# Down weights of a mixture-of-experts feed-forward transferred in two parts

## What was changed

The down weights are transferred in two parts, of 5 chunks (units 0 to 2) and 4 chunks (units 3 and 4). Each has its semaphore. In the first half, units 0 to 2 wait for the first, units 3 and 4 for the second.

```diff
+DOWNS_FIRST = 3
-        s_first, s_sel, s_downs, s_rows, s_late, s_out = (
-            sem(n) for n in ("s_first", "s_sel", "s_downs", "s_rows", "s_late", "s_out"))
+        s_first, s_sel, s_rows, s_late, s_out = (
+            sem(n) for n in ("s_first", "s_sel", "s_rows", "s_late", "s_out"))
+        s_downs = sems("s_downs", 2)
...
-                if k == 0:
-                    wait(s_downs, 16)
+                if n == 0:
+                    wait(s_downs[u >= DOWNS_FIRST], 16)
                 wait(*hid_when(n, u))
...
             sp.dma_start(packs["selectors"][:], t["selectors"]).then_inc(s_sel, 16)
-            sp.dma_start(packs["downs"][:], t["downs"]).then_inc(s_downs, 16)
+            split = (UNITS[DOWNS_FIRST - 1][-1] + 1) * D
+            for part, cols in enumerate((slice(0, split), slice(split, NCH * D))):
+                sp.dma_start(packs["downs"][:, cols], t["downs"][:, cols]).then_inc(s_downs[part], 16)
             sp.dma_start(packs["late"][:], t["late"]).then_inc(s_late, 16)
```

## The computation

```python
def ffn(x):                                   # 16 experts, top 2, plus a shared one
    scores = softmax(x @ Wg.T)
    wk, idx = top_k(scores, 2)
    cw = sum(one_hot(idx, 16) * wk[..., None], axis=1)
    h = gated_mlp_act(einsum('td,edh->teh', x, W1))        # u * silu(g)
    return einsum('te,teh,ehd->td', cw, h, W2) + gated_mlp_act(x @ Ws1) @ Ws2
x = x + 0.5 * ffn(layernorm(x))
x = x + attention(layernorm(x))               # 16 heads of 8, causal
x = x + 0.5 * ffn(layernorm(x))
```

## Baseline

| | |
|---|---|
| median of 3 runs | 106.72 us (106.51 to 111.84) |
| profiled execution | 107.95 us, span 106.2 us on its slowest core |
| spans of cores 0 to 7 | 106.2, 104.0, 105.1, 104.6, 103.8, 104.7, 104.2, 103.9 us |
| granted TensorE clock, cores 0 to 7 | 1.0, but for cores 2 and 3 with 0.994 |
| TensorE busy, core 0 | 98.0 us (92% of the span) |
| share of the chain that ended last, core 0 | PE 69%, DMA 12% (all of it the down weights), DVE 7% |
| transfer of the down weights | issued at 5.14 us on core 0 |
| first down product, cores 0, 1, 2, 3, 5, 6 | 17.5, 15.4, 16.0, 15.4, 16.0, 15.4 us |

### Profiler output for the unedited kernel

The page is one execution under the profiler, slowest core; times in us unless marked ns, Lnnn a source line. Parts: engine busy times, 40 slices in busy tenths (PEclk is TensorE's granted clock), DMA queues, the critical chain, the costliest instruction groups (busy, mean ns, idle before and its releaser), DMA issues.

```text
span 106.2 us, 3123 instructions; the slowest of 8 cores (103.8 to 106.2 us)
## 1 busy us (share of the span) xinstructions
PE 98.0 (92%) x1226; PEld 79.9 (75%) x1226; DVE 75.7 (71%) x206; ACT 65.7 (62%) x125; POOL 46.1 (43%) x93
## 2 busy tenths in 40 slices
PE   5989973999999999989989999999999999999991
PEld 2367953999999975776757575756785999999990
DVE  5556399554848579999999979788723573776951
ACT  5165961796590271696666895978998932696200
POOL 7514751459799121232723444271458483220000
PEclk9999999999999999999999999999999999999999
DMA  2899998400000000000000000000000000000101
GB/s 66 165 218 280 317 162 182 99 9 0 0 3 6 0 0 6 3 0 6 0 0 6 0 6 0 6 0 3 0 6 0 0 6 0 0 0 0 49 6 49
DMA packets 2558, 4.42 MB, mean 42 GB/s; under 512 B 368, under 2 KB 1520, under 8 KB 2416
## 3 DMA queue, kind: packets, MB, share of 16 engines
q1 hardware_dynamic: 2544, 4.22, 16.9%
HBM read 3.96 MB, written 0.26 MB: 40 GB/s over the span
## 4 chain that ended last, share of the span: by engine, by line
PE 69%; DMA 12%; DVE 7%; ACT 4%; SPq 4%; issue 2%; POOL 0%; POOLq 0%
PE ps L351 19%; PE ps L383 15%; DMA c_downs<-in_downs 12%; PE ps L570 9%; PE ps L459 4%; DVE neg_max L1380 4%; PE ps L508 4%; PE ps L342 3%; PE ps L394 3%; PE ps L608 2%; PE ps L469 2%; PE ps L580 2%; ACT probs_a L1067 1%; PE ps L321 1%; PE ps L311 1%
## 5 line engine op out<-in xcount | busy, mean ns | idle before, releaser
L351 PE MATMUL ps<-xf_parts,up_parts 128*128 128x256 f32 x216 | 30.3, 289 | 0.2 <-POOL up_parts L842 0.2
L351 PEld LDWEIGHTS ps<-xf_parts,up_parts 128*128 128x128 f32 x216 | 27.0, 189 | 0.8 <-POOL up_parts L842 0.7
L383 PE MATMUL ps<-c_downs,hid 128*128 128x128 f32 x144 | 18.1, 275 | 1.8 <-DMA c_downs<-in_downs 1.8
L383 PEld LDWEIGHTS ps<-c_downs,hid 128*128 128x128 f32 x144 | 17.1, 192 | 2.1 <-DVE product L1305 2.0
L1380 DVE TENSOR_REDUCE neg_max<-ps 128x2 f32<-128x768 f32 (+1 forms) x16 | 16.7, 1085 | 1.5 <-PE ps L469 1.3
L852 POOL TENSOR_TENSOR hid<-product,spread 128x512 f32<-128x512 f32 x10 | 12.7, 1284 | 10.3 <-ACT spread L1033 10.0
L1067 ACT ACTIVATE probs_b<-ps 128x1024 f32<-128x1024 f32 (+1 forms) x16 | 14.1, 921 | 2.6 <-PE ps L508 2.5
L1305 DVE TENSOR_TENSOR product<-ps,act 128x512 f32<-128x512 f32 x16 | 10.8, 686 | 3.0 <-PE ps L351 2.7
L1041 ACT ACTIVATE act<-ps 128x512 f32<-128x512 f32 (+1 forms) x20 | 10.6, 561 | 1.7 <-PE ps L351 1.6
L459 PE MATMUL ps<-stacked 32*128 32x256 f32 (+1 forms) x96 | 9.4, 315 | 1.0 <-DVE neg_max L1380 0.3
L508 PE MATMUL ps<-q_less,stacked 32*128 32x256 f32 (+1 forms) x96 | 9.4, 305 | 0.4
(11 more groups left out here) (116 smaller groups left out, 174.0 us busy)
## 6 DMA issues: line engine op xcount, KB each, us to landing
c_rows<-in_rows SPq DMA_DIRECT2D x1, 1026.0 KB, 16.4
probs_b<-in_w_up SPq DMA_DIRECT2D x4, 256.0 KB, 5.5
c_downs<-in_downs SPq DMA_DIRECT2D x1, 576.0 KB, 12.3
c_late<-in_late SPq DMA_DIRECT2D x1, 512.0 KB, 14.0
c_selectors<-in_selectors SPq DMA_DIRECT2D x1, 320.0 KB, 9.4
x_all<-in_x SPq DMA_DIRECT2D x2, 128.0 KB, 5.0
probs_b<-in_w_up SPq DMA_DIRECT2D x1, 128.0 KB, 3.7
out<-x_all SPq DMA_DIRECT2D x1, 128.0 KB, 1.9
```

The costliest lines, as they stand in the source:

```text
L351: last = mm(bank[:, i * HALF:(i + 1) * HALF], up_parts[a][:, ch, side, :], xf_parts[n][:, b, :], start=(e == 0), stop=(e == len(UP_TERMS) ...
L383: last = mm(out, hid[:, k % HID_SLOTS, j * HALF + i * P:j * HALF + (i + 1) * P], c["w_down"][:, UNITS[u][j], :], start=first, stop=(u == N ...
```

## On the chip

Faster: a run takes 0.74% less time than it did.

The kernel with the change took 106.45 us (median of 14 runs, 105.95 to 116.46); the kernel before took 107.41 us (14 runs, the three of the first table among them, 106.36 to 112.67). The ratio is 0.9926, with a 95% interval of 0.9899 to 0.9953.

The account below looks back on a forecast made before the run. The prediction took core 0's TensorE to be held by the down-weight transfer. Removing 256 KB, about 1.3 us, took its span from 106.2 to near 104.9 us; it forecast 105.6 us without showing that sum, range 104.9 to 106.8.

Parts of the forecast that it names:

- the wait of core 0 for the down weights: Before core 0's first down product, TensorE sat idle 1.8 us until the down weights landed, 12.3 us after issue.
- the last 256 KB: The down weights outside the first 320 KB, no longer awaited before the first product; worth about 1.3 us.
- The added issue of 0.43 us: One more transfer issue on the sync queue, behind the first part; claimed to cost nothing.
- the later wait for the second part: At the fourth down unit, behind 20 products of 0.275 us; a landing near 18 us should cost nothing.
- later stages keep the gain: After the down products, waits for VectorE or ScalarE may take part of the earlier start, but most should stay.
- a gain of 1.3 us on the slowest core: Core 0's span, 106.2 us, was to end near 104.9 us through the earlier first down product.
- the wait left over: Before core 0's first down product, about 0.4 us remains, the first part landing near 16.1 us instead of 17.4.
- the 195 GB/s of the stretch of the wait: Rate of core 0's transfers while it waits, used to price 256 KB at about 1.3 us if parts arrive in order.
- The rival of the prediction: Shared transfer engines: first part no earlier than the whole, further issue delaying it up to 0.4 us; 107.1 us, no chance given.

## Review

### Why the prediction was right in its mechanism and wrong in its size

**The main cause.** The first down product waited for 576 KB of which it needs 64 KB and the first three units together 320 KB. On a core whose transfer was slow this held TensorE for up to 1.8 us (core 0 of the profiled execution; 0.4 us on core 2, 0.7 us on core 5, nothing on the other five). With the change no core waits in either of its two profiled executions, and the kernel takes 0.9926 of the time before (0.9899 to 0.9953). With the two transfers kept but both awaited at the start, it is 1.0038 (0.9998 to 1.0078): the gain is the wait alone. The weights come late because 1.5 MB of transfers issued behind them cost them time: with these held back they landed at most 9.3 us after their issue, where it had been up to 12.3, and the ratio was 0.9921.

**Right: the direction, and where the time lay.** The forecast named the wait of core 0 for the down weights as what made it the last core, and said that the last 256 KB need not be awaited. Core 0's first down product moved from 17.5 to 15.7 us, its last from 36.8 to 34.9 us. Part of that is luck: in the profiled execution with the change both parts were on core 0 by 15.9 us. The split shows on core 2, where the second part landed at 16.6 us and the first down product ran at 15.2, and in the kernel that awaits both parts, whose core 2 waited 1.7 us.

**Right: nothing new binds.** The added issue of 0.43 us and the later wait for the second part were put at no cost. In the profiled execution with the change no core shows a wait for the second part, which landed at most 11.0 us after its issue at 5.6 us.

**Right: later stages keep the gain.** Core 0 began its down products 1.8 us earlier and its span fell by 1.9 us, from 106.2 to 104.3.

**Wrong: the base that the gain was taken from.** This is the step that failed. The forecast summed a gain of 1.3 us on the slowest core of one profiled execution, and its 105.6 us lies 1.1 us under the median of 106.72 us, which came from other executions; why 1.1 and not 1.3 it does not say. The measured gain is 0.8 us. The wait of 1.8 us belonged to the profiled execution, which took 107.95 us, slower than any of 17 undisturbed executions measured later (106.64 to 107.87). An execution of 106.72 us has little of that wait in it: at 1.67 to 1.85 us from span to time, its slowest core spans about 104.95 us (an estimate), where the slowest core of an execution with the change spans 104.5 us in the mean of nine. The sum should have stayed with one execution: the forecast put core 0 at 104.9 us after the change, and with the 1.75 us that lay between span and time in that profile this is 106.65 us. By the same reckoning 105.6 us meant a slowest core of 103.85 us, the span of a middling core without the wait and not that of the slowest of eight. The undisturbed executions with the change took 105.95 to 106.88 us, 106.25 us in the mean. Over the 17 undisturbed executions of before the slowest core spanned 105.6 us in the mean, not 106.2; with the change, measured beside them, it spanned 104.8 us.

**Wrong: the time of the last 256 KB, and the wait left over.** The forecast turned the last 256 KB into 1.3 us by the 195 GB/s of the stretch of the wait, so that 0.4 us of 1.8 would remain. In the kernel that awaits both parts, on the core with late weights, the second part landed 1.9 us after the first (15.3 and 17.2 us), and the core's transfers moved 152 GB/s between the two. TensorE was ready at about 15.65 us, so the first part was in time: awaited alone, it would have cost nothing. On a late core the change is thus worth its whole wait, up to 1.8 us and more than was said, as far as this one late core shows. Over the executions it is worth less, 0.8 us, since the slowest core of most executions is less late than core 0 was in the profile.

**The rival of the prediction,** that packets of all transfers share the engines and the first part lands no earlier than the whole, giving 107.1 us, was half right. The packs behind do delay the down weights: with them held back these landed after 8.1 to 9.3 us instead of 8.3 to 12.3, and that alone brought 0.9921 (0.9885 to 0.9958). But the first part did land earlier than the whole: 7.3 to 9.7 us after its issue in the profiled execution with the change, where the single transfer took 8.3 to 12.3.

**Still open:** whether the packs behind cost time in the core's transfer engines or in the memory; and the exact price of a wait removed in full. With the first half's down products reading other weights, so that nothing waits, there is one undisturbed execution (106.27 us); over the undisturbed dies of six executions its cores spanned 104.2 us in the mean, and those of the kernel with the change, measured beside it, 104.3. Two different remedies that end at the same ratio, 0.9926 and 0.9921, also bear out that little is left.

### What to carry to other kernels

In a program of eight cores timed by its slowest, a wait that strikes one core in six is paid in most executions: look at the same wait on every core, and ask of each whether it was late in this execution alone. Take a gain off the time of the execution in which the wait was seen, never off the median of others, and check the forecast against the cores that do not have the wait: they are the floor, and the slowest of them counts (104.1 to 105.1 us here), not a middling one. Awaiting the first part of a load alone, or holding back loads that nobody needs yet, removes such a wait equally well here.

### What the runs showed of the hardware

One transfer of 576 KB, issued at 5.1 us on each core, landed 8.3 to 12.3 us later on the eight cores of one execution. With 1.5 MB less in flight behind it, the range was 8.1 to 9.3 us. The slow core is not a fixed one: seven of the eight were the slowest in one or other of 17 executions. The share of time for which the transfer engines are busy does not tell their rate. Core 0 before (the last two figures are that share and GB/s):

```profile
10.00:12.00 2.00, 2.00 (x19) 2.00 (x19) 0.00 (x0) 1.54 (x3) 1.83 (x2) 1.00 1.00 304
14.00:16.00 2.00, 1.34 (x11) 0.97 (x10) 1.97 (x9) 1.18 (x3) 1.47 (x6) 1.00 1.00 157
```

Equally busy, they moved 304 and 157 GB/s. The transfers in flight were not the same ones, and no run here parts the reasons.
